# A nine-layer audio tower in fp32: fused norms, attention fronts and MLPs, ternary products in three bf16 parts, expert rows scattered

## The chip, the cores and the metric

The kernel runs on one core of one Trainium2 chip. The metric is the device time of one execution in microseconds. The core has TensorE (PE, matrix products into PSUM banks of 512 fp32 columns), VectorE (DVE), ScalarE (ACT), GpSimd (POOL) and SyncE (SP, which here only issues DMAs). Each has its own queue of instructions; semaphores order them against each other.

## The reference

Sixteen samples become 128 tokens each of 256 channels, 2048 tokens in all. Then eight layers each add their output to `h`, always on a layer norm of `h`:

```python
h = tok(x)
h = h + mlla(layernorm(h))        # linear attention block, then x + fc2(gelu(fc1(ln(x))))
h = h + L0_ffn(layernorm(h))      # relu MLP 256-1024-256, weights rounded to -1, 0, 1
h = h + L1_attn(layernorm(h))     # q, k, v; q and k to unit length; (q * sum(k * v)) @ Wout
h = h + L1_ffn(layernorm(h))      # ternary MLP with a layer norm (gain, bias) of the 1024 hidden values
h = h + L2_attn(layernorm(h))     # softmax attention with rotation, 16 heads
h = h + L2_ffn(layernorm(h))      # a causal attention block, then 8 experts, two per token, 512 slots each
h = h + L3_attn(layernorm(h))     # mamba with quantised products
h = h + L3_ffn(layernorm(h))      # routed attention of 8 experts
```

In the ternary layers a weight is `clip(round(w / (mean|w| + eps)), -1, 1)`. In the expert layer a token's two rows go to slots of its experts (rows beyond 512 are dropped), each expert computes `gelu(x @ W1 + b1) @ W2 + b2`, and the token receives the two results times their gates.

## The kernel before

All activations lie in SBUF with channels on the partitions: `h`, `x`, `a`, `b`, `c`, `d` are [128, 2, 2048] fp32 each (`CC` = 2 halves of the 256 channels), `hid` is [128, 8, 512]. Work goes in `NG` = 4 groups of `G` = 512 tokens (4 samples of 128).

Every step is a `Stage`: a block in which each engine has its own program, with semaphores of its own, and all engines meet at its border. So a layer is a row of stages, one after the other. `layernorm` (L149) sums the two channel halves on POOL (L183), takes the mean with a product with a constant matrix (L171), subtracts it on VectorE (L213), squares on ScalarE (L193), takes the variance by products (L175), Ln and Exp on ScalarE (L197, L199) and scales on VectorE (L219, L225), for all four groups ahead of the products that need it. `dense` (L235) makes 512-column products with an epilogue on ScalarE or VectorE. `mlp` (L302) makes for each group eight up products into four banks, their activation into `hid` (L330), and then the down products (L320); TensorE works all of it in fp32.

`ternary` (L704) is a stage on VectorE for each weight: sum of absolute values, its spread over partitions by a tiny product, comparison with plus and minus half the mean. `gated_sum` (L749) is norm, `dense` for q, k, v, two uncentred norms for the lengths of q and k, a stage of VectorE and POOL for the sums, and `dense` for the output. `absmean_ffn` (L788) is norm, two ternary stages, and one fused stage with up products (L813), GELU (L848), hidden mean (L822) and variance (L830), gain and bias on VectorE (L887, L888) and down products (L838).

`rope_attention` (L1134) and `moe_block` (L1156) each run norm(s), `dense` for q and k, `value_rows` (products with tokens on the output's partitions, L971), `rope` (partner product L911, sine on VectorE L927, cosine on POOL L919, addition L932) and `softmax_attention`, which the change leaves as it is. Then `moe_block` goes on with `dense`, a norm, `route` (top 2 and slots), a stage in which POOL scatters 32 times 128 token rows to `rows_in` in HBM (L1209), `experts` and `combine`. In `experts` TensorE makes for each expert eight transposes of its rows (L1357), 16 up products (L1367), and for each of four blocks of 128 slots a one-row product that brings the bias `b2` (L1377) and eight down products (L1379). VectorE copies the result (L1425) and ScalarE's queue stores it to `rows_out` in slot order. In `combine` POOL gathers each token's two rows (L1452, 32 gathers), VectorE weighs and adds them, TensorE transposes and VectorE adds to `h`.

The weights of a layer are loaded by SP at its first norm (L161). ScalarE's table of functions is loaded by itself when a function needs another, except where `preload_act_table_set` names the set that has both Ln and Exp.

## Time and profile before

| | us |
|---|---|
| median of 3 runs | 2729.55 |
| lowest, highest | 2725.31, 2731.16 |
| the profiled execution | 2722.84 |
| its span | 2721.1 |

In the profile's rows PE is a matrix instruction (an fp32 product is two of them, two passes), PEld a weight load, and "banks" are the PSUM banks. L-numbers are lines of the kernel before. The matmuls are pipelined: the duration of one includes its way through the array, so their rate is read from starts, or from a row that joins many. The granted clock is given as a share of 2.4 GHz: 0.50 is the lower level, 1.2 GHz, and a value between is a mixture in time. A window of the trace gives each engine's busy time in it; the stage borders were taken from the first instructions that waited for the border.

### The profile page before, as it was taken

The page shows a single profiled execution, that of the slowest core. Times are in us where ns is not written, and L with a number is a line of the kernel's source. Part 1 is how long each engine was busy: PE and PEld are TensorE (multiplying, and loading weights), DVE is VectorE, ACT ScalarE, POOL GpSimd, SP SyncE. Part 2 cuts the span into 40 slices and gives each one's busy share as a digit, 9 for nine tenths or more (in the row PEclk, how much of TensorE's full clock was granted, in tenths as well). Part 3 has the DMA queues.
Part 4 walks back from the last instruction along what each step waited for, and adds up shares of the span by engine and source line. Part 5 has one row for each costly group of instructions (what it writes and reads, how often), then busy time and mean ns, then how long its engine had stood idle before and what let it go on. Part 6 is the DMA issues. An engine that isn't in the chain of part 4 may idle for free. (4 is left out here: it accounts for less than half of the span.)

```text
span 2721.1 us, 27760 instructions
## 1 busy us (share of the span) xinstructions
PE 2032.7 (75%) x7846; PEld 1094.0 (40%) x7870; DVE 1375.3 (51%) x2147; ACT 1171.1 (43%) x2797; POOL 608.3 (22%) x464
## 2 busy tenths in 40 slices
PE   5683997985798868786871899934366989987576
PEld 3251443432333434343441466612133555554255
DVE  4356112015444289627752000047876888887534
ACT  3562222143333348424740111114556777876323
POOL 1010000002000142133214000050004988881000
PEclk8896998997898989898995899955656999997787
DMA  2000000000000100000003222130003210200100
GB/s 90 0 0 0 0 31 0 0 16 31 0 0 16 62 1 1 16 0 0 1 1 117 77 93 93 47 94 0 0 3 62 62 33 30 62 1 1 64 16 32
DMA packets 28495, 78.62 MB, mean 29 GB/s; under 512 B 3551, under 2 KB 14312, under 8 KB 24696
## 3 DMA queue, kind: packets, MB, share of 16 engines
q1 hardware_dynamic: 20520, 62.94, 7.1%
q0 software_dynamic: 3072, 8.39, 1.1%
q10 hardware_dynamic: 4802, 6.02, 0.7%
q8 instruction: 53, 0.87, 0.1%
q14 instruction: 48, 0.39, 0.0%
HBM read 62.45 MB, written 14.89 MB: 28 GB/s over the span
## 5 line engine op out<-in xcount | busy, mean ns | idle before, releaser
L1837 PE MATMUL banks<-dbl,consts 128*128 128x512 f32 x512 | 242.6, 597 | 2.1 <-ACT a L1888 1.2
L1089 ACT ACTIVATE hid<-banks,neg 128x128 f32<-128x128 f32 x512 | 180.2, 380 | 140.2 <-DVE neg L1113 121.4
L1937 DVE TENSOR_TENSOR_SCAN hid<-banks,hid 128x1024 f32<-128x1024 f32 x86 | 196.5, 2285 | 20.6 <-ACT banks L1871 15.1
L1881 ACT ACTIVATE dbl<-banks,dbn 128x256 f32<-128x256 f32 x384 | 154.9, 478 | 83.7 <-PE banks L1828 83.7
L183 POOL TENSOR_TENSOR x<-h 128x512 f32<-128x512 f32 x32 | 39.5, 1266 | 621.4 <-POOLq L63 421.2
L1828 PE MATMUL banks<-consts,hid 128*128 128x128 f32 x688 | 100.0, 281 | 41.0 <-DVE hid L1937 23.4
L175 PE MATMUL banks<-hid,consts 128*128 128x512 f32 x240 | 113.6, 629 | 17.5 <-ACT hid L193 17.5
L187 ACT ACT_TABLE_LOAD x15 | 19.2, 1283 | 241.6 <-PEq L63 241.6
L313 PE MATMUL banks<-x,weights 128*128 x256 | 115.0, 608 | 10.4 <-ACTq L325 5.6
L1828 PEld LDWEIGHTS banks<-consts,hid 128*128 128x128 f32 x688 | 81.0, 143 | 94.7 <-DVE hid L1937 52.2
L1379 PE MATMUL banks<-w,hid 128*128 128x256 f32 x512 | 119.1, 386 | 0.0
L247 PE MATMUL banks<-x,weights 128*128 x224 | 105.3, 630 | 16.9 <-ACTq L253 15.4
L1367 PE MATMUL banks<-c,w 128*128 128x512 f32 x256 | 114.1, 604 | 1.4 <-DVE c L1418 1.4
L330 ACT ACTIVATE hid<-banks,vecs 128x512 f32<-128x512 f32 x64 | 44.0, 687 | 164.9 <-PE banks L313 164.9
L1837 PEld LDWEIGHTS banks<-dbl,consts 128*128 128x128 f32 x512 | 88.1, 192 | 66.0 <-issue 62.2
L1089 ACT ACTIVATION_READ_ACCUMULATOR hid<-banks,neg 128x1 f32 x512 | 112.1, 219 | 0.0
L320 PE MATMUL banks<-hid,weights 128*128 128x512 f32 x256 | 111.2, 592 | 0.0
L171 PE MATMUL banks<-x,consts 128*128 128x512 f32 x80 | 59.3, 902 | 61.1 <-POOL x L183 60.8
L1379 PEld LDWEIGHTS banks<-w,hid 128*128 128x128 f32 x512 | 94.6, 190 | 22.2 <-issue 10.6
L1113 DVE TENSOR_REDUCE neg<-banks 128x8 f32<-128x1024 f32 x64 | 78.4, 1225 | 47.1 <-PE banks L1036 31.8
L1922 POOL TENSOR_TENSOR hid<-inv,x 128x1024 f32<-128x1024 f32 x42 | 98.6, 2367 | 7.2 <-PE banks L1828 6.2
L1400 ACT ACTIVATE hid<-banks,vecs 128x512 f32<-128x512 f32 x64 | 44.0, 688 | 130.1 <-PE banks L1367 129.3
(418 smaller groups left out, 4294.0 us busy)
## 6 DMA issues: line engine op xcount, KB each, us to landing
w<-in_moe SPq DMA_DIRECT2D x16, 1024.0 KB
x<-b_rows SPq DMA_DIRECT2D x32, 256.0 KB, 3.2
weights<-in_L_ffn SPq DMA_DIRECT2D x1, 4104.0 KB, 12.6
weights<-in_L_ffn SPq DMA_DIRECT2D x2, 2048.0 KB, 7.7
rows_in<-c SPq DMA_DIRECT2D x2, 2048.0 KB, 9.5
c<-rows_in SPq DMA_DIRECT2D x8, 512.0 KB, 8.9
rows_out<-d ACTq DMA_DIRECT2D x8, 512.0 KB, 9.6
scale<-b_rows SPq DMA_DIRECT2D x16, 256.0 KB, 3.2
```

What stands on the lines that cost most here:

```text
L175: mm = nc.tensor.matmul(var[g], k.const("avg"), sq[:, g * CC + c], start=c == 0, stop=c == CC - 1)
L247: mm = nc.tensor.matmul(banks[m % nb][:], w[:, c, m * P:(m + 1) * P], groups(src[:, c], g), start=c == 0, stop=c == kc - 1)
L313: mm = nc.tensor.matmul(up[m % 4][:], w1[:, c, m * P:(m + 1) * P], groups(src[:, c], g), start=c == 0, stop=c == CC - 1)
L320: mm = nc.tensor.matmul(down[m][:], w2[:, h, m * P:(m + 1) * P], hid[:, h], start=h == 0, stop=h == hc - 1)
L1089: ins = nc.scalar.activation(e[:, c, h * N:(h + 1) * N], src[:, h], ACT.Exp, bias=neg[:, c, h:h + 1], accum_out=tot[:, c, h:h + 1])
L1367: mm = nc.tensor.matmul(ps[2 + m % 4], w1[u][:, c, m * P:(m + 1) * P], xT[u][:, c], start=c == 0, stop=c == CC - 1)
L1379: mm = nc.tensor.matmul(dst, hid[:, m, q * P:(q + 1) * P], w2[u][:, m], start=False, stop=m == HC - 1)
L1828: mm = nc.tensor.transpose(hT[a][:, o:o + P], H[i % NH][:, c, at:at + N], k.const("ident"))
L1837: mm = nc.tensor.matmul(yT[a], k.const("ident"), zT[i % 2][:, 2 * a:2 * a + 2].rearrange("p b m -> p (b m)"), start=n == 0, stop=n == ST - 1)
L1881: ins = nc.scalar.activation(zT[i % 2][:, b], hT[u][:, t * C:(t + 1) * C], ACT.Copy, scale=dbn[:, g * BG + b, ST + n:ST + n + 1])
L1922: v.tensor_tensor(H[i % NH], dx[q % NP], wide(b_wide[n]), ALU.mult).then_inc(s["input_ready"], 1)
L1937: v.tensor_tensor_scan(fold(h), fold(dA[i % 2]), fold(h), 0.0, ALU.mult, ALU.add).then_inc(s["scanned"], 1)
```

## The change

- `Norm` is the layer norm as pieces for one group each (pair, mean, centre, square, var, root, scale), so that other stages can run it between their own steps.
- `normed_mlp` takes the place of `layernorm` and `mlp` in the first MLP and in `L0_ffn`. Group g+1 is normed while group g is computed; the down product of chunk n-8 follows the up product of chunk n. It also brings the next ternary layer's raw weights and rounds them on VectorE into bf16 (`Ternary`), so the `ternary` stages of the two MLP layers are gone.
- With `split`, x and the hidden values are written as three bf16 parts (high, middle, low), and each product with a ternary weight is made as three bf16 matmuls.
- `gated_sum` becomes one stage over steps t: norm of group t, products of group t-1, gate and output of group t-2.
- `absmean_ffn` becomes one stage with norm and splits; the gain is applied with the high part, the root of the variance after the down product, the bias as a small product of its own; means and variances are taken of pairs that POOL adds.
- `attention_front` takes the place of norm(s), `dense`, `value_rows` and `rope`, for both attentions. The first one's output product (`enter`) moves into the second's front. Both layers' weights are loaded ahead.
- Token rows carry four more values (place, two gates, first expert; `ROW` = 260). In `experts` VectorE adds the bias, applies the gate and works out the place of each row, POOL scatters the rows to their token's places in `rows_back`, and `combine` reads that with four plain loads. The loops of `experts` are written out.

The diff, cut to its core:

```diff
+class Norm:
+    def pair(self, pool, j, src, dst):
+        self.nc.gpsimd.tensor_tensor(dst[:, 0], src[:, 0], src[:, 1], ALU.add).then_inc(self.s["paired"], 1)
...
+    def root(self, act, j):
+        scale = self.k.scale[:, j % 4]
+        act.wait_ge(self.s["var_ready"], j + 1)
+        self.nc.scalar.activation(scale, self.var_bank, ACT.Ln, bias=self.k.eps(self.eps)).then_inc(self.s["log_ready"], 1)
+        act.wait_ge(self.s["log_ready"], j + 1)
+        self.nc.scalar.activation(scale, scale, ACT.Exp, scale=-0.5).then_inc(self.s["scale_ready"], 1)
...
+def normed_mlp(k, src, w1, w2, b1, act, finish, gain=None, bias=None, split=False, coming=None, raw=None, turned=None, eps=None):
...
+                def raise_(n):
+                    g, m = n // HC, n % HC
+                    if n >= 2:
+                        pe.wait_ge(s["hidden_ready"], n - 1)
+                    if m == 0:
+                        pe.wait_ge(s["x_low"] if split else s["normed"], g + 1 if split else per * (g + 1))
                     for c in range(CC):
+                        for i in range(3 if split else 1):
+                            moving = xs[:, g % 2, i, c] if split else at(x, g)[:, c]
+                            mm = nc.tensor.matmul(up[n % 2], w1[:, c, m * P:(m + 1) * P], moving, start=c == 0 and i == 0,
+                                                  stop=c == CC - 1 and (i == 2 or not split))
...
+                norm.mean(pe, 0, at(x, 0)), norm.var(pe, 0)
+                for n in range(NSTEP + HC):
+                    g, m = n // HC, n % HC
+                    if g + 1 < NG and m == 1:
+                        norm.mean(pe, g + 1, at(x, g + 1))
+                    if g + 1 < NG and m == 3:
+                        norm.var(pe, g + 1)
+                    if n < NSTEP:
+                        raise_(n)
+                    if n >= HC:
+                        lower(n - HC)
...
+                for n in range(NSTEP + 2):
+                    g, m = n // HC, n % HC
+                    if n < NSTEP:
+                        hidden(n)
+                    if split and 0 <= n - 1 < NSTEP:
+                        high(n - 1)
+                    if split and 0 <= n - 2 < NSTEP:
+                        middle(n - 2)
...
+def gated_sum(k, w):
...
+                for t in range(NG + 2):
+                    if t < NG:
+                        norm.mean(pe, t, at(x, t))
+                    if 1 <= t <= NG:
+                        if t == 1:
+                            pe.wait_ge(s["weights_in"], 16)
+                        pe.wait_ge(s["normed"], CC * t)
+                        for m in range(4):
+                            product(t - 1, m)
+                    if t < NG:
+                        norm.var(pe, t)
+                    if 1 <= t <= NG:
+                        product(t - 1, 4), product(t - 1, 5)
+                        lengths(t - 1)
+                    if t >= 2:
+                        out(t - 2)
...
+def absmean_ffn(k):
...
+                for g in range(NG):
+                    for m in range(HC + 2):
+                        if g + 1 < NG and m < HC:
+                            raise_((g + 1) * HC + m)
+                        if m >= 2:
...
+                            lower(g * HC + m - 2)
...
+                    if g + 1 < NG:
+                        hidden_mean(g + 1)
+                    hidden_var(g)
...
+                for g in range(NG):
+                    if g + 1 < NG:
+                        hidden((g + 1) * HC), hidden((g + 1) * HC + 1)
+                    high(g * HC)
+                    for m in range(HC):
+                        if m + 1 < HC:
+                            high(g * HC + m + 1)
+                        middle(g * HC + m)
+                        if g + 1 < NG and m + 2 < HC:
+                            hidden((g + 1) * HC + m + 2)
+                        square(g * HC + m)
...
+                    if g + 1 < NG:
+                        negative_mean(g + 1)
+                    deviation(g)
...
+def attention_front(k, norms, heads_of, values, q, kk, vn, cos, sin, swap, coming, awaited=None, clear=None, enter=None):
...
+                    if work:
+                        value(g, 0), partner(g, 0), partner(g, 1)
+                    if len(own) > 1:
+                        norm.var(pe, own[1])
+                    if work:
+                        value(g, 1), partner(g, 2), partner(g, 3)
+                    if entering:
+                        into(t, 1)
...
-                    nc.tensor.matmul(dst, k.const("ones")[0:1], b2[u][:], start=True, stop=False)
...
+                def give(e):
...
+                        st.after(v.tensor_tensor(own, ps[6 + t].rearrange("p (q n) -> p q n", q=2), b2[u][:].unsqueeze(1).to_broadcast([P, 2, C]), ALU.add))
+                        for q in range(2):
+                            ins = v.tensor_scalar(own[:, q], own[:, q], gate[:, u, 2 * t + q:2 * t + q + 1], None, ALU.mult)
+                        ins.then_inc(s["out_ready"], 1)
...
+                        nc.gpsimd.indirect_dma_start(out=rows_back, out_offset=bass.IndirectOffsetOnAxis(ap=dest[:, u, q:q + 1], axis=0),
+                                                     in_=yo[u][:, q], in_offset=None).then_inc(sent[u], 16)
```

## Rows read from the trace of the kernel before

**Rows 1.** The page: the span, and each engine's busy time, share and instructions

```profile
PE 2032.7 (75%) x7846; PEld 1094.0 (40%) x7870; DVE 1375.3 (51%) x2147; ACT 1171.1 (43%) x2797; POOL 608.3 (22%) x464
```

**Rows 2.** Windows cut at stage borders; columns stand in the first row

```profile
core 0: us, PE busy (x) PEld busy (x) DVE busy (x) ACT busy (x) POOL busy (x), PEclk, DMA share, GB/s
262.50:397.30 134.80, 124.08 (x280) 54.35 (x280) 24.80 (x40) 38.17 (x54) 4.93 (x4) 0.97 0.00 0
397.30:545.10 147.80, 126.78 (x284) 55.84 (x284) 28.40 (x36) 33.04 (x50) 4.93 (x4) 0.91 0.04 14
545.10:670.90 125.80, 91.74 (x184) 38.73 (x184) 39.41 (x56) 49.06 (x75) 14.33 (x12) 0.82 0.02 9
670.90:875.00 204.10, 173.71 (x380) 72.11 (x380) 94.58 (x148) 70.62 (x101) 4.94 (x4) 0.92 0.03 11
875.00:975.70 100.70, 73.84 (x184) 36.99 (x184) 43.49 (x49) 25.87 (x49) 33.89 (x52) 0.88 0.13 53
...
1103.90:1239.10 135.20, 100.19 (x244) 48.05 (x240) 61.08 (x81) 36.92 (x66) 38.48 (x56) 0.91 0.02 8
...
1504.30:1770.20 265.90, 258.37 (x896) 161.72 (x896) 20.87 (x24) 49.13 (x68) 0.00 (x0) 0.98 0.23 77
1770.20:1820.90 50.70, 11.01 (x32) 4.64 (x32) 19.56 (x48) 0.00 (x0) 31.32 (x32) 0.53 0.39 93
1820.90:2721.10 900.20, 648.26 (x2736) 382.95 (x2744) 657.37 (x972) 532.94 (x1034) 347.77 (x156) 0.81 0.10 30
...
415.40:430.90 15.50, 1.17 (x4) 1.00 (x4) 12.59 (x12) 0.00 (x0) 0.00 (x0) 0.50 0.00 1
```

**Rows 3.** Order of time, TensorE: start us, us, engine, line, operation, count

```profile
297.51 13.90 PE L320 MATMUL banks<-hid,weights 128*128 128x512 f32 x32
...
2542.80 1.04 PE L247 MATMUL banks<-hid,wt 128*128 x4 [0.32 <-DVE h L1635]
```

**Rows 4.** Order of time, ScalarE

```profile
609.41 3.23 ACT L193 ACTIVATE hid<-a 128x512 f32<-128x512 f32 x6
...
737.96 1.28 ACT L863 ACT_TABLE_LOAD   x1
739.26 0.69 ACT L863 ACTIVATE scale<-banks,consts 128x512 f32<-128x512 f32 x1
739.96 1.28 ACT L865 ACT_TABLE_LOAD   x1
...
741.90 1.28 ACT L848 ACT_TABLE_LOAD   x1
```

**Rows 5.** Groups and order of time of the rotation stage, 940 to 976 us

```profile
L919 POOL TENSOR_TENSOR b<-b,consts 128x512 f32 x8 | 12.2, 1544 | 0.0
L932 DVE TENSOR_TENSOR b<-b,scale 128x512 f32 x8 | 11.6, 1484 | 0.0
...
973.98 1.29 DVE L932 TENSOR_TENSOR b<-b,scale 128x512 f32 x2
```

**Rows 6.** Order of time, the norm ahead of the ternary MLP

```profile
407.25 0.69 ACT L197 ACTIVATE scale<-banks,consts 128x512 f32<-128x512 f32 x1 [0.73 <-PE banks L175]
```

**Rows 7.** DMA issues: KB each, median us from issue to landing

```profile
weights<-in_L_ffn SPq DMA_DIRECT2D x1, 4104.0 KB, 12.6
...
rows_in<-b,to_row POOLq DMA_INDIRECT x32, 2.4
```

**Rows 8.** One of POOL's 32 scatters, and the last copy of the experts

```profile
1462.08 0.96 POOL L1209 DMA_INDIRECT rows_in<-b,to_row  x1 [0.30 <-issue]
...
1769.43 0.69 DVE L1425 COPY d<-banks 128x512 f32<-128x512 f32 x1 [7.78 <-PE banks L1379]
```

**Rows 9.** Order of time, TensorE, one block of an expert

```profile
1529.34 0.69 PE L1377 MATMUL banks<-b,consts 1*128 1x256 f32 x2
1529.96 3.72 PE L1379 MATMUL banks<-w,hid 128*128 128x256 f32 x16
1533.61 0.69 PE L1377 MATMUL banks<-b,consts 1*128 1x256 f32 x2
```

More of the change, by code:

```diff
@@ new lines, in normed_mlp, with _ @@
+def normed_mlp(k, src, w1, w2, b1, act, finish, gain=None, bias=None, split=False, coming=None, raw=None, turned=None, eps=None):
+    nc, ps, hid, x, HC = k.nc, k.ps, k.hid, k.x, 8
+    at = lambda ap, g: ap[:, :, g * G:(g + 1) * G]
+    NSTEP = NG * HC
+    per = CC * (1 if bias is None else 2)
+    up, down = ps[2:4], lambda g, m: ps[4 + 2 * (g % 2) + m]
+    xs, hs = split_buffers(k) if split else (None, None)
+    with ExitStack() as ctx:
+        gamma = k.sb(ctx, "gamma", [P, 6])
+        rest = k.sb(ctx, "rest", [P, 3, G]) if split else None
+        with Stage(k, "weights_in", *NORM, *TERNARY, "up_ready", "hidden_ready", "down_ready", "finished", "consumed", "x_high", "x_rest",
+                   "x_middle", "x_low", "high", "rest_ready", "middle", "low", "step") as s:
+            norm = Norm(k, s, squares=k.sq)
+            tern = Ternary(k, s, ternary_halves(raw, turned), eps, gamma) if raw is not None else None
+            @s.block.sync
+            def _(sp):
+                if raw is not None:
+                    sp.dma_start(raw, coming).then_inc(s["raw_in"], 16)
+                    sp.wait_ge(s["raw_in"], 16)
+            @s.block.tensor
+            def _(pe):
+                def raise_(n):
[4 more added lines that the diff above has]
+                        pe.wait_ge(s["x_low"] if split else s["normed"], g + 1 if split else per * (g + 1))
@@ L345, with _ @@
+            @s.block.gpsimd
+            def _(pool):
+                for g in range(NG):
+                    norm.pair(pool, g, at(src, g), at(x, g))
 WIN, KW = 22, 45
@@ new lines, in add @@
+                def add(g):
+                    for m in range(CC):
+                        dve.wait_ge(s["out_ready"], CC * g + m + 1)
+                        own = at(h, g)[:, m]
+                        nc.vector.scalar_tensor_tensor(own, ps[6 + m], k.vec("L1_attn_bout", m), own, ALU.add, ALU.add).then_inc(s["h_done"], 1)
+                for t in range(NG + 2):
+                    if t < NG:
+                        norm.centre(dve, t, at(h, t), at(x, t))
+                    if t >= 2:
+                        gate(t - 2)
+                    if t < NG:
+                        norm.scale(dve, t, at(x, t))
+                    if t >= 2:
+                        add(t - 2)
@@ L802, in absmean_ffn @@
-    up, mean, var, down = ps[0:4], ps[4], ps[5], ps[6:8]
-    first, second = range(HC // 2), range(HC // 2, HC)
-    with Stage(k, "up_ready", "up_free", "hidden_ready", "paired", "mean_ready", "centred", "squared", "squares_used", "log_done",
-               "scale_ready", "step", "hidden_scaled", "down_ready", "down_free") as s:
-        @s.block.tensor
-        def _(pe):
-            def make(g, ms):
-                for m in ms:
-                    if g * HC + m >= 4:
-                        pe.wait_ge(s["up_free"], g * HC + m - 3)
+    part = C / (HC * P)
@@ new lines, in lower @@
+                def lower(n):
+                    g, m = n // HC, n % HC
+                    if m == 0 and g >= 2:
+                        pe.wait_ge(s["finished"], CC * (g - 1))
+                    pe.wait_ge(s["low"], n + 1)
+                    for c in range(CC):
+                        for i in range(3):
+                            mm = nc.tensor.matmul(down(g, c), w2[:, m, c * P:(c + 1) * P], hs[i][:, m], start=m == 0 and i == 0,
+                                                  stop=m == HC - 1 and i == 2)
+                    mm.then_inc(s["consumed"], 1)
@@ new lines, in hidden_mean @@
+                def hidden_mean(g):
+                    last = min(g + 2, NG)
+                    pe.wait_ge(s["centred"], CC * last)
+                    if g:
+                        pe.wait_ge(s["minus_ready"], g)
+                    for i in range(4):
+                        pe.wait_ge(s["hidden_paired"], 4 * g + i + 1)
+                        mm = nc.tensor.matmul(norm.mean_bank, k.const("avg"), pairs[:, i], start=i == 0, stop=i == 3)
+                    mm.then_inc(s["hidden_mean"], 1)
```

1224 lines of the change are left out of this document (909 added, 315 removed).

## The prediction

> **What bounds the kernel now.** I read first the busy line of the page, then a table of windows cut at the stage borders, then the order of time inside each stage. The busy line alone misleads: TensorE is busy for 75% of 2721.1 us, yet it is idle or cold in many places [rows 1]. The windows show that there is no single bound [rows 2]. The three MLPs and the experts run at 0.91 to 0.98 of the TensorE clock and almost wholly on TensorE. The ternary stage (15.5 us) is VectorE alone, the combine stage (50.7 us) has TensorE busy for 11 us, the gated layer and the two attention fronts have TensorE busy for 73%, 73% and 74%. The last 900.2 us (mamba, the last layer, the output) are not touched. So the change can win in two ways: less TensorE work, where TensorE is the bound, and overlap, where stages run one after the other.
>
> **Unit prices.** An fp32 matmul over 512 columns is two passes. 32 passes take 13.90 us, less the tail of the last, so a pass is 0.429 us and a matmul 0.86 [rows 3]. A bf16 pass: four in 1.04 us; if the last shows its own 0.215 and the 0.17 by which an fp32 row of 32 exceeds 32 starts, the starts lie 0.22 apart [rows 3]. I take 0.215 at 2.4 GHz (half of 0.429), so three bf16 parts cost 0.645 in place of 0.86. ScalarE: six independent squares in 3.23 us, 0.54 each; from a bank with a bias 0.69 alone, 0.60 in a row [rows 4]. VectorE: two in 1.29, so 0.62 each, and 1.24 for 1024 columns, of which I take 1.1 where one instruction replaces two [rows 5]. A switch of ScalarE's table is 1.28, and Ln, then Exp, then Gelu is three loads, 3.84 us [rows 4].
>
> The Trainium skill, page ScalarE: Activation LUTs, section What ACT_TABLE_LOAD costs, puts a switch at about 2.66 us with a drain. The trace disagrees: the Ln begins 1.30 us after its load began [rows 4]. By the page the 23 loads of the new gated-norm MLP would cost 32 us more than I count.
>
> **The change, part by part.** (Stage times before: [rows 2].)
>
> 1. *First MLP with its norm*, 134.8 us. All 280 passes stay. The norm of group 0 is still a chain ahead: in the norm before the ternary MLP (start 397.3) the first Ln comes at +10, with four groups' means ahead of it [rows 6]. In the new order only group 0's passes run: pair and cold mean to +3.9 (estimate), centre and square to 5.8, four cold variance passes to 8.7, loads, Ln and Exp to 12.6, scale and bias to 14.8. Then 256 x 0.429 = 109.8, three further norms of six passes 7.7, cold start 1.7, last finish and border 3.5: 137.5, so **+3**. Here the overlap wins nothing, since the norm's TensorE work (10.3 us) moves into a TensorE-bound loop. ScalarE (12 us of 30 a group) and the weights' ternary steps on VectorE (about 12 us in all) are hidden.
>
> 2. *Ternary MLP*, 147.8 us with norm and ternary stage. The ternary stage (15.5) is gone. Entry: 12.4 + scale 1.3 + four splitting operations of 1024 columns 4.4 = 18.4. First group: no down product yet, so ScalarE sets the pace: per chunk Relu 0.60, high 0.54, middle 0.54 = 1.68, and once a group 7.1 (two squares, Ln, Exp, two splits, two loads): 20.6. Groups 2 and 3: twelve bf16 passes a chunk, 2.58, x8 + norm 2.6 = 23.2 each; group 4 20.6. Tail of eight down chunks 10.3, finish and border 2.1; stalls of x_low behind ScalarE about 3. Sum 121.4: **-26**. ScalarE is at 20.6 and VectorE at 16 to 20 a group beside TensorE's 23.2: all three are close, the weak point of this part.
>
> 3. *Gated layer*, 125.8 us. 184 passes as before, 79 us. Entry 10.3 (one preload, so no switches), cold ramp 2.5, passes 73, then the last group's chain with nothing to hide it: two roots, two scalings of 1024, product and sum, POOL twice (1.54 each at most [rows 5]), of which 5.4 lie past the last product, the last eight passes cold 6.9, add and border 1.3. Sum 99.4: **-26**.
>
> 4. *Gated-norm MLP*, 204.1 us. TensorE falls from 380 passes to 384 bf16 (82.6 us), 32 of means and variances (pairs are now summed by POOL for both; 27.5), norms 10.3 and a small bias product 1.6: 122. But ScalarE per chunk is Gelu 0.50 (no bias operand), high with gain 0.60, middle 0.54, square 0.54 = 2.2; x8 17.6, norm and split 4.6, mean and deviation 2.0, six loads 7.7: 31.8 us for each of groups 0 and 1, 23.4 for group 2. At each group's turn stands a chain that nothing hides: low part 0.8, down 1.3, hidden mean 3.6, during which ScalarE waits 5.2; then the hidden variance, 2.9 more. So 39.9 + 39.9 + 31.5. Before them entry 18.6, eight chunks 14, bias and mean 3.5: 36. After them 13.4 + 12.9. Sum 173.6; for VectorE operations held up by POOL I add 6: 180, **-24**.
>
> 5. *Front of the first attention*, 100.7 us. Entry 11, VectorE's memset of 4096 columns costing about 1 of it; ramp 2.5; 114 passes 48.9 and the value rows 14.1, cosines and additions of the last group 4: 80.5, **-20**. The zeros are now 8.4 MB; at 12.6 us for 4 MB [rows 7] that is 26 us, hidden by the front and the attention behind. The weights of both layers (2 MB, about 6 us by the same row) are there before they are wanted at +11.
>
> 6. *Second front with the output product before it*, 135.2 us. 176 passes 75.5 and values 14.1 = 89.6; three steps of fill of about 5, 10 and 13 us, a 2 us gap where POOL's pairing waits for the entering of group 3, tail 4, some TensorE work falling into the fill: 109, **-26**.
>
> 7. *Route and scatter*: four small VectorE steps, +0.3. Rows are 1040 bytes instead of 1024. The trace has no such row; POOL sets the pace at 0.96 + 0.30 us [rows 8]. Ends: nothing, and 36 us if each waited for its landing of 2.4 us [rows 7] in place of 1.26. I take 0, since POOL's cost is per row, not per byte.
>
> 8. *Experts*, 265.9 us. 32 blocks lose a one-row bias product: block 4.27 us, of which 0.62 from bias to product [rows 9], and about 0.08 for the switch. 32 x 0.7 = **-22** (20 to 27). VectorE's bias, gate and aim (about 5 us an expert) and POOL's four scatters (5) lie beside 28 us of TensorE. The scatter's wait stands ahead of `take` and `give` only after 14 us, when it is long done.
>
> 9. *Combine*, 50.7 us. From the last product: add and two scalings 1.5, two scatters 2.2, landing 2.4, border 1; loads of 4 MB 12.6 [rows 7]; sums, transposes, additions of the last half 6; border 0.6. That is 26 from 1769.4 against 51.5 [rows 8]: **-25**.
>
> Sum: 3 - 26 - 26 - 24 - 20 - 26 + 0.3 - 22 - 25 = -166. The profiled execution took 2722.84 us (span 2721.1), which gives 2557. The median of the three runs, 2729.55, is 6.7 above it, and the lowest 2.5; I forecast **2558 us**.
>
> **Rivals.**
>
> *A. Neighbours get in each other's way.* In the rotation stage a VectorE addition of two SBUF operands takes 1.48 us beside POOL and 0.65 without, and POOL's own 1.54 [rows 5]. In part 4 all three VectorE operations of a chunk have two such operands, and POOL now pairs all the time. If all 24 of a group were held up, VectorE would need 24 x 1.48 + 5 = 40 us, and with the turn 48 a group instead of 40: +25. The same waits, and those between the near-equal engines of part 2, may take another 25 in parts 2, 3, 5 and 6. That gives 2608. Against it: the pair without POOL at the end of that same stage took 1.29 for two, so only what really meets POOL is hit. The Trainium skill, page SBUF — State Buffer, section Who interferes with whom, calls this an exclusive lock between VectorE (two SBUF inputs) and a GpSimd operation that reads SBUF; by that rule, the trace agrees, and the sum of both (20 + 10 us a group) still lies under ScalarE's 32.
>
> *B. The clock.* TensorE in parts 2 and 4 waits for ScalarE; in the ternary stage, with it idle, the granted clock is at the lower level, 0.50 [rows 2]. If half of the bf16 work ran at 1.2 GHz: 82 us more TensorE, of which ScalarE's slack covers half, +40: 2598.
>
> *C. Slower than before.* If the five steps of a chunk (activation, high, rest, middle, low) ran one after the other with the products instead of overlapping, a chunk in parts 2 and 4 would take 3.6 + 2.6 = 6.2 us instead of 2.6 to 4: at most +170, just 2728. It decides above 6.3 us a chunk. Against it: the lags of one and two chunks and the rings of three and two buffers in the code.
>
> *D. More is won.* If the stages' stalls are fewer (turns of part 4 hidden, ramps shorter) and the bias products go with 0.84 each, another 25: 2533. A second cause: Ln and Exp, two loads of 1.28 us in the rows [rows 4], may share one in the new order; six fewer in part 4 are 8 us.
>
> **How the numbers follow.** Forecast (within 25 us) 0.52, A 0.25, B 0.08, D 0.12, C 0.03. The range reaches over A and D with the bounds of parts 7 and 8: 2520 to 2615. No change that can be measured is within 0.2% (5 us); only C comes near. Faster 0.97, same 0.01, slower 0.02.
>
> **What would show it.** Right: bf16 passes 0.215 apart; stages of about 137, 121, 99, 180, 80, 109, 244 and 26 us; in part 4 ScalarE the busiest with waits of 5 and 3 us on the mean and variance; an expert every 29 us; no ternary stage. Wrong: VectorE operations of 1.4 us in part 4, a clock of 0.5 to 0.7 in parts 2 and 4, scatter calls over 1.3 us, or an expert above 30 us.

## The result and the profile after

The changed kernel takes 2662.2 us (median of 4 runs, 2661.7 to 2662.5) against 2729.7 for the kernel before beside it: a ratio of 0.976, 95% interval 0.9745 to 0.9782. It is faster, by 67.5 us where 172 were forecast, and 47 us above the upper end of the range. The profiled execution took 2661.95 us, span 2660.2. The windows of the changed kernel, cut at the stage borders (columns as in [rows 2]):

```profile
263.20:282.50 19.30, 12.54 (x24) 5.23 (x24) 13.60 (x24) 11.02 (x17) 4.93 (x4) 0.85 0.00 0
282.50:427.40 144.90, 129.53 (x282) 55.61 (x282) 36.79 (x48) 44.30 (x58) 4.93 (x4) 0.91 0.05 16
427.40:553.50 126.10, 100.73 (x401) 42.71 (x410) 77.08 (x104) 81.61 (x128) 4.93 (x4) 0.91 0.04 15
553.50:655.20 101.70, 85.42 (x184) 36.47 (x184) 35.09 (x40) 45.05 (x65) 13.07 (x12) 0.92 0.03 10
655.20:877.20 222.00, 145.92 (x479) 57.39 (x488) 110.93 (x142) 123.51 (x184) 52.98 (x36) 0.87 0.00 0
877.20:967.30 90.10, 73.56 (x184) 36.84 (x184) 36.01 (x49) 26.28 (x49) 29.56 (x52) 0.88 0.28 118
967.30:1098.00 130.70, 103.44 (x928) 57.20 (x928) 110.55 (x162) 98.14 (x544) 33.23 (x32) 0.94 0.00 1
1098.00:1224.40 126.40, 102.74 (x240) 48.93 (x240) 57.91 (x80) 36.05 (x65) 35.38 (x56) 0.91 0.00 0
1224.40:1491.30 266.90, 161.55 (x1132) 90.50 (x1148) 146.48 (x290) 113.53 (x566) 72.29 (x68) 0.81 0.09 33
1491.30:1728.40 237.10, 231.74 (x832) 154.26 (x832) 36.38 (x117) 45.26 (x65) 28.76 (x30) 0.98 0.25 92
1728.40:1756.10 27.70, 6.28 (x32) 5.24 (x32) 10.99 (x15) 0.00 (x0) 1.92 (x2) 0.65 0.41 161
1756.10:2660.20 904.10, 650.72 (x2736) 384.07 (x2744) 657.45 (x972) 532.46 (x1034) 347.42 (x156) 0.81 0.10 30
```

Beside [rows 2] and the forecast (us):

| part | before | forecast | after | miss |
|---|---|---|---|---|
| 1 first MLP with its norm | 134.8 | 137.5 | 19.3 + 144.9 | +26.7 |
| 2 ternary MLP | 147.8 | 121.4 | 126.1 | +4.7 |
| 3 gated layer | 125.8 | 99.4 | 101.7 | +2.3 |
| 4 gated-norm MLP | 204.1 | 180 | 222.0 | +42 |
| 5 first front | 100.7 | 80.5 | 90.1 | +9.6 |
| 6 second front with output product | 135.2 | 109 | 126.4 | +17.4 |
| attentions and route (two windows) | 128.2, 265.2 | +0.3 | 130.7, 266.9 | +3.9 |
| 8 experts | 265.9 | 243.9 | 237.1 | -6.8 |
| 9 combine | 50.7 | 25.7 | 27.7 | +2.0 |
| the untouched rest | 900.2 | 900.2 | 904.1 | +3.9 |

The misses add up to 105.7, and the execution is 105 above its forecast of 2557. Nine tenths lie in three places: part 4, which is 18 us slower than before; part 1, where a whole norm that I had counted out still runs; and the two fronts.

*Part 1.* The first window above is the old norm. The diff exchanges only the call of the MLP. The call of the norm ahead of it stays, and the fused stage takes the same norm of the same tensor again and writes it to the same place. The second window is 7.4 us too long, and the order of time shows where (idle time before an instruction and what ended it stand in brackets):

```profile
305.29 5.31 PE L458 MATMUL banks<-x,weights 128*128 128x512 f32 x12
...
307.91 1.28 ACT L282 ACT_TABLE_LOAD   x1
309.21 0.69 ACT L282 ACTIVATE scale<-banks,consts 128x512 f32<-128x512 f32 x1
309.91 1.28 ACT L284 ACT_TABLE_LOAD   x1
311.21 0.63 ACT L284 ACTIVATE scale<-scale 128x512 f32<-128x512 f32 x1
311.86 1.28 ACT L499 ACT_TABLE_LOAD   x1
...
313.89 8.42 PE L458 MATMUL banks<-x,weights 128*128 128x512 f32 x12 [3.29 <-ACT hid L499]
```

ScalarE goes to Ln, Exp and back for the second group's norm. In the first group no down product is there to fill TensorE's queue, so it stands for 3.3 us, and the next twelve passes take 8.4 us instead of 5.2: they run at the lower level (granted clock 0.50 from 315 to 319).

*Part 4.* What ScalarE waited for in its three long groups:

```profile
ACT a L1296 <- PE banks L1218: 19.6, 10, 4.1
ACT minus L1300 <- PE banks L1241: 18.2, 3, 7.7
ACT hid L1296 <- PE banks L1218: 5.7, 3, 3.1
```

The first and third rows, 25.3 us, had no term in my sum: Gelu waits for an up product. The second row is the wait for a hidden mean. Its three are the one at the stage's entry (3.3) and two turns of a group; the third turn lies just behind that window. The turns by themselves:

```profile
742.74 0.60 ACT L1300 ACTIVATE minus<-banks 128x512 f32<-128x512 f32 x1 [7.22 <-PE banks L1241]
795.45 0.60 ACT L1300 ACTIVATE minus<-banks 128x512 f32<-128x512 f32 x1 [7.66 <-PE banks L1241]
840.27 0.60 ACT L1300 ACTIVATE minus<-banks 128x512 f32<-128x512 f32 x1 [7.16 <-PE banks L1241]
```

I had forecast 5.2 each; they are 7.3 on average. The other half of the story is that VectorE's instructions are longer than the 0.68 and 0.75 us that they take with POOL quiet (k3 below):

```profile
L1389 DVE TENSOR_TENSOR c<-rest,b 128x512 bf16<-128x512 f32 x31 | 29.6, 957 | 0.0
L1385 DVE SCALAR_TENSOR_TENSOR rest<-hid,vecs,b 128x512 f32<-128x512 f32 x16 | 16.0, 998 | 21.4 <-ACT b L1307 21.4
```

*Fronts.* At each group's border TensorE waits for POOL, whose queue has the pairing behind the four cosine products:

```profile
906.04 2.49 POOL L1811 TENSOR_TENSOR b<-b,consts 128x512 f32<-128x512 f32 x2 [0.94 <-PE banks L1666]
908.49 1.26 POOL L253 TENSOR_TENSOR x<-h 128x512 f32<-128x512 f32 x1
909.80 1.46 PE L259 MATMUL banks<-x,consts 128*128 128x512 f32 x2 [2.98 <-POOL x L253]
911.05 8.44 PE L1648 MATMUL banks<-x,weights 128*128 128x512 f32 x16
```

2.98 us idle, and again the passes behind it are slow (16 in 8.4 us; they would take 6.9). The first front has two such borders of 3.0 us, the second four, of 3.1 to 4.0 us.

### The profile page after: what moved, and what is told of

The parts are those of the page before. It is cut to its first block and busy times, and to the rows that moved or that the text cites. A ratio compares the mean times of both kernels' runs of the same rounds, so it can differ in the third digit from the quotient of the medians.

```text
span 2660.2 us, 27067 instructions
## 1 busy us (share of the span) xinstructions
PE 1967.4 (74%) x8024; PEld 1067.4 (40%) x8066; DVE 1458.5 (55%) x2286; ACT 1280.3 (48%) x2967; POOL 651.3 (24%) x500
## 5 line engine op out<-in xcount | busy, mean ns | idle before, releaser
L2208 PE MATMUL banks<-a,w 128*128 128x512 f32 x256 | 112.8, 600 | 1.3 <-DVE a L2248 1.3
L2218 PE MATMUL banks<-w,hid 128*128 128x256 f32 x512 | 112.6, 381 | 0.8 <-ACT hid L2238 0.8
L253 POOL TENSOR_TENSOR x<-h 128x512 f32<-128x512 f32 x20 | 25.0, 1266 | 310.7 <-issue 283.4
L2808 DVE TENSOR_TENSOR_SCAN weights<-banks,weights 128x1024 f32<-128x1024 f32 x42 | 96.0, 2286 | 7.8 <-ACT banks L2742 7.8
L2248 DVE COPY a<-banks 128x1024 f32<-128x1024 f32 x8 | 9.8, 1225 | 145.5 <-PE banks L2197 145.5
L2742 ACT ACTIVATE banks<-a,A 128x508 f32<-128x508 f32 x128 | 83.5, 698 | 5.0 <-DVE banks L2827 5.0
L1229 PE MATMUL banks<-b,tern 128*128 128x512 bf16 x126 | 45.6, 448 | 52.5 <-DVE c L1389 52.3
L292 DVE SCALAR_TENSOR_TENSOR x<-x,scale 128x512 f32<-128x512 f32 x40 | 25.9, 689 | 106.6 <-ACT scale L284 106.6
L2742 ACT ACTIVATE banks<-b,A 128x508 f32<-128x508 f32 x128 | 83.7, 700 | 0.0
```

The source lines that it names most:

```text
L1229: mm = nc.tensor.matmul(down(g, c), w2[:, m, c * P:(c + 1) * P], hs[i][:, m], start=m == 0 and i == 0, stop=m == HC - 1 and i == 2)
L2208: mm = nc.tensor.matmul(ps[2 + m % 4], w1[e % 2][:, c, m * P:(m + 1) * P], xT[e % 2][:, c], start=c == 0, stop=c == CC - 1)
L2218: mm = nc.tensor.matmul(dst, hid[:, m, q * P:(q + 1) * P], w2[e % 2][:, m], start=m == 0, stop=m == HC - 1)
L2742: ins = nc.scalar.activation(t(dA[i % 2][:, c]), t(groups(delta[ch], g)), ACT.Exp, scale=A[:, ch * ST + n:ch * ST + n + 1])
L2808: v.tensor_tensor_scan(fold(h), fold(dA[i % 2]), fold(h), 0.0, ALU.mult, ALU.add).then_inc(s["scanned"], 1)
```

## The experiments

Differences below are between medians, against k0_again. The kernel before took 2724.5 us beside k0, k5, k6 and k7, and 2725.6 beside the others, so the others are compared with 2661.6 + 1.1 = 2662.7. The gated-norm MLP is measured from POOL's first pairing in it to the first pairing of the front behind it, which is 224.2 us in the changed kernel.

### The changed kernel again: k0_again

No edit.

> The changed kernel again, as the reference for the runs beside it on this chip: 2655 to 2664 by every theory, the gated-norm MLP at 222 to 228 us (the kernel without the extra norm had 227.7 in it with the same instructions, at a granted clock of 0.85 instead of 0.87).

2661.60 us. The gated-norm MLP is 224.2 again and its groups turn at the same tenths of a microsecond.

### The extra norm out: k1_no_norm

```diff
         dwconv3(k, d, a, taps2, k.vec("L0_attn_cpe2_b"))
-        layernorm(k, a, x, gain=k.vec("L0_attn_norm2_g"), bias=k.vec("L0_attn_norm2_b"))
```

> The separate norm ahead of the first MLP, whose result the fused stage writes again, is taken out of the changed kernel; the output stays the same. If that stage lies on the path for all of its 19.3 us (its window in the profile of the changed kernel, 263.2 to 282.5), the time falls from 2662.2 to 2643. Rival: it also covered the load of the ternary layer's weights or warmed TensorE for the entry of the next stage; then 2 to 5 us come back and the time is 2645 to 2648.

2647.66 us, 15 less. The first pairing of the MLP starts at 265.21 instead of 283.21: 18.0 us. The norm did lie on the path. The number is within the rival's, but not for its reason: the entry behind is not slower (MLP 144.0 after 144.8). What comes back comes 370 us later: 3.5 us in the gated-norm MLP, whose instructions are the same (see the last section). It starts 18.5 us earlier and ends 15.0 earlier, and nothing more is lost behind it.

### A lag of three chunks: k2_lag3

```diff
-                    for m in range(HC + 2):
+                    for m in range(HC + 3):
...
-                        if m >= 2:
-                            if g == 1 and m == 2:
+                        if m >= 3:
+                            if g == 1 and m == 3:
                                 pe.wait_ge(s["bias_step"], 5)
-                            lower(g * HC + m - 2)
+                            lower(g * HC + m - 3)
```

> In the gated-norm MLP the down product of a chunk is queued on TensorE three chunks behind the up products instead of two. Theory: the loop runs round a cycle through two chunks (middle copy on ScalarE, low part on VectorE, down product, up product of four chunks later, Gelu, square, high copy, middle copy: 0.54 + 0.8 + 1.3 + 1.3 + 0.5 + 0.54 + 0.6 and some 0.8 of hops, 6.4 us per two chunks, 7.3 beside POOL), because an up product stands behind a down product in TensorE's queue. With three chunks a turn of it costs no more, so a chunk falls from 3.2 to 3.7 us to about 2.4, at ScalarE's own pace: 8 to 12 us a group in two groups and some in the first chunks of the third, time 2642 to 2650. Rival (VectorE held up by POOL, or ScalarE itself, sets the pace): no change, 2660 to 2664.

2648.24 us, 14.5 less; the stage goes from 224.2 to 209.4. In the first group Gelu started at 699.59, 705.03, 710.57 and 716.08 before, 5.5 us a chunk, and now at 700.47, 702.60, 707.17, 709.30 and 711.43: 2.13 a chunk, with one norm in between, where the prediction had 2.2. ScalarE's waits in the three groups:

```profile
ACT minus L1300 <- PE banks L1241: 20.4, 3, 8.6
ACT scale L282 <- PE banks L276: 4.8, 2, 4.6
...
ACT a L1296 <- PE banks L1218: 3.8, 4, 2.1
```

In the changed kernel one turn of the cycle looks like this:

```profile
700.94 0.61 PE L1229 MATMUL banks<-b,tern 128*128 128x512 bf16 x2 [3.16 <-DVE c L1389]
...
702.65 2.34 PE L1218 MATMUL banks<-d,tern 128*128 128x512 bf16 x5 [0.22 <-issue]
...
705.03 0.60 ACT L1296 ACTIVATE a<-banks 128x512 f32<-128x512 f32 x1 [3.21 <-PE banks L1218]
```

An up product (L1218) stands behind a down product (L1229), which needs VectorE's low part of a chunk whose middle copy ScalarE has only just made. So most of the 25.3 us of waits for up products came from the order of TensorE's queue: 3.8 are left. The stage lost less than that, since other waits grew; the three turns now take 25.6 us instead of 22.0. Ten of the 14.8 us come from the first group (48.8 to 39.2), 1.6 from the second and 3.6 from the third. The size expected for the cycle (6.4 to 7.3 us per two chunks) was too low for the worst stretch (11 us), in part because of the clock: from 699.6 to 716.1 the mean granted clock is 0.79, and an up product behind the stop takes 2.3 us or more instead of 1.46. With the lag of three it is at the upper level from 700.5 to 711.4.

### POOL's pairings made small: k3_small_pool

```diff
-                        mm = nc.tensor.matmul(norm.mean_bank, k.const("avg"), pairs[:, i], start=i == 0, stop=i == 3)
+                        mm = nc.tensor.matmul(norm.mean_bank, k.const("avg"), hid[g % 2][:, 2 * i], start=i == 0, stop=i == 3)
...
-                    nc.gpsimd.tensor_tensor(pairs[:, i], hid[g % 2][:, 2 * i], hid[g % 2][:, 2 * i + 1], ALU.add).then_inc(s["hidden_paired"], 1)
+                    nc.gpsimd.tensor_tensor(pairs[:, i, 0:8], hid[g % 2][:, 2 * i, 0:8], hid[g % 2][:, 2 * i + 1, 0:8], ALU.add).then_inc(s["hidden_paired"], 1)
...
-                    nc.gpsimd.tensor_tensor(own, own, squares[:, 2 * i + 1], ALU.add).then_inc(s["squares_paired"], 1)
+                    nc.gpsimd.tensor_tensor(own[:, 0:8], own[:, 0:8], squares[:, 2 * i + 1, 0:8], ALU.add).then_inc(s["squares_paired"], 1)
```

> POOL's sums of pairs in the gated-norm MLP, of hidden chunks and of squares, cover 8 of the 512 columns, and the mean is taken of every second chunk without the pairing: this leaves the other half of mean and variance out, TensorE's work is the same. If VectorE being held up by POOL sets the pace (rest and low part at 0.95 to 0.99 us on average against 0.7 alone, 24 operations a group), the loops lose 6 us a group and the ends of the groups 1.2 for the last pair twice: 2635 to 2642. If the cycle through TensorE's queue sets the pace, only the low part's excess, once in two chunks, and the ends of the groups go: 2650 to 2656.

The kernel leaves half of the hidden mean and variance out. 2646.84 us (its four runs spread from 2641.4 to 2650.2, and the one profiled, 2650.0, is near the upper end), the stage 209.2: 15 less, between the two expectations. VectorE's groups:

```profile
L1389 DVE TENSOR_TENSOR c<-rest,b 128x512 bf16<-128x512 f32 x32 | 21.9, 683 | 0.3 <-ACT b L1311 0.2
L1385 DVE SCALAR_TENSOR_TENSOR rest<-hid,vecs,b 128x512 f32<-128x512 f32 x16 | 12.0, 747 | 21.0 <-ACT b L1307 21.0
```

0.96 and 1.00 us fall to 0.68 and 0.75. VectorE's busy time falls by 17.5 us in a stage where it was busy for half of the time, and the stage is 15 us shorter. The edit also makes POOL's own pairings short, and at the turns TensorE waits for these: ScalarE's waits for the hidden mean fall by 3.0 us. So up to 15 us are VectorE's, and this run does not part the two.

### Both together: k10_lag3_small_pool

The diffs of the last two together.

> The lag of three chunks and POOL's small pairings together (these leave half of the hidden mean and variance out, as before). Each alone took 15 us from the gated-norm MLP (224 to 209). If they are two independent costs (the order of TensorE's queue; VectorE held up by POOL), together they give 27 to 30 less, the stage at 194 to 197 us and the time at 2630 to 2636. If both only loosen the same cycle, together they give hardly more than one, 17 to 21: stage 203 to 207, time 2640 to 2645.

2628.92 us, the stage 188.5: 35.7 below 224.2, where the two alone gave 14.8 and 15.0. They are two costs, not one cycle loosened twice. But the sum is 6 us more than 29.8 and lies beyond both expectations, in the stage and in the time. The excess is in the second group: each edit alone takes 1.6 us from its 52.7, with TensorE's granted clock at 0.83, and both together 8.5, with the clock at 0.88. With both gone the stage is 8.5 us from the forecast of 180.

### One table load for Ln and Exp: k4_preload

```diff
                 def deviation(g):
+                    nc.scalar.preload_act_table_set("natural_log_exp_and_others")
                     a.wait_ge(s["squares_used"], 4 * (g + 1))
```

and the same line ahead of each Ln of the norms in the three MLPs.

> In the three MLPs ScalarE's set of tables with both Ln and Exp is loaded ahead of each Ln by hand, so that Ln and Exp need one load of 1.28 us instead of two. 16 loads of 1.28 us go, of which those at the stages' entries (3), at the first group's root of each stage (3) and at the turns of the gated-norm MLP (4) lie on the path, and the two inside its loops in part: about 11 x 1.28 = 14 us, 2648; no less than 2642. Rival: a load takes its place each time (the set is loaded twice, or the load by hand comes late): 2660 to 2664.

2649.23 us, 13.5 less: the first MLP 141.9 (144.8), the ternary one 124.2 (127.7), the gated-norm one 217.9. At the first turn:

```profile
737.30 1.28 ACT L1321 ACT_TABLE_LOAD   x1
...
740.12 0.69 ACT L1323 ACTIVATE rstd<-banks,consts 128x512 f32<-128x512 f32 x1 [1.54 <-PE banks L1254]
740.84 0.63 ACT L1325 ACTIVATE rstd<-rstd 128x512 f32<-128x512 f32 x1
741.48 1.28 ACT L1299 ACT_TABLE_LOAD   x1
```

The first load lies under the wait for the variance; Exp follows Ln without one. 12 loads go (2, 4 and 6 in the three stages), not the 16 that I expected, and the time is worth 10 or 11 of them: nearly every load that goes was on the path.

### The order in the fronts: k5_front

```diff
+                for j in steps[0]:
+                    pair(j)
                 for t in range(LAG + NG + 1):
                     g = t - LAG
-                    for j in steps[t]:
+                    for j in steps[t + 1] if t + 1 < len(steps) else []:
                         pair(j)
```

and `into(t, 1)` on TensorE moved ahead of the first `value`, `entered(t, 1)` on VectorE ahead of the first `scale`.

> In both attention fronts POOL pairs the channels of the next group before it multiplies by the cosines of the present one, and the second half of the entering product is issued two steps earlier on TensorE and VectorE. Theory: each group border of the fronts costs TensorE 3.0 to 4.0 us of idle time, because the pairing stands behind the cosines in POOL's queue, and 1.5 to 2 us more at the lower clock after it: 2 borders in the first front, 5 in the second: 7 x 5 = 35 us at most, of which in the second front half stays, since there the pairing also waits for VectorE: 15 to 25 us less than the changed kernel. Rival: the pairing at another time holds up VectorE's additions, or the next wait is as late: 0 to 5 us.

2642.13 us, 19.5 less. The two fronts, each from its first work to the first instruction of the attention behind it, in the changed kernel and here:

```profile
879.70:968.70 89.00, 73.56 (x184) 36.84 (x184) 35.06 (x51) 25.00 (x48) 29.57 (x53) 0.88 0.27 115
1098.10:1225.80 127.70, 102.74 (x240) 48.92 (x240) 58.47 (x82) 36.04 (x65) 35.38 (x56) 0.90 0.00 0
```

```profile
878.70:957.90 79.20, 69.71 (x184) 35.70 (x184) 35.76 (x51) 24.78 (x48) 29.68 (x53) 0.93 0.31 129
1087.30:1203.70 116.40, 96.41 (x240) 46.44 (x240) 63.40 (x82) 35.84 (x65) 37.28 (x57) 0.95 0.00 0
```

-9.8 and -11.3 us. TensorE's busy time falls by 10.2 for the same matmuls: half of the gain is clock.

### Fillers in TensorE's stop: k6_fill

```diff
+                    if n == 6 and not split:
+                        for _ in range(4):
+                            nc.tensor.matmul(ps[6], k.const("avg"), at(x, 0)[:, 0], start=True, stop=True)
                     if n < NSTEP:
                         raise_(n)
```

> In the first MLP four products of 512 columns whose result nobody reads are put on TensorE in front of the seventh up product, where it waits 3.3 us for ScalarE's switch to Ln, Exp and back to Gelu. They take the time in which it would wait. If the idle stretch is what makes the clock fall (granted 0.50 from 313.9 to 319.8 in the changed kernel), the slower passes behind it go, and the stage is 3 to 4 us shorter: time 3 to 4 below the changed kernel. Rival: the fall has another cause; then nothing, or 0.2 us more.

2661.65 us: nothing in the total. But the stage does what was expected, 141.8 against 144.8 us, with the granted clock at the upper level where it had fallen:

```profile
299.00:308.00 9.00, 9.00 (x22) 3.97 (x22) 1.29 (x2) 4.49 (x7) 0.00 (x0) 1.00 0.01 2
308.00:318.00 10.00, 10.00 (x24) 4.30 (x24) 6.59 (x6) 6.41 (x8) 0.00 (x0) 1.00 0.00 0
```

So the slow passes did follow from the idle stretch. The 3 us are lost again, and 2 more, in the gated-norm MLP (229.5 instead of 224.2), 230 us later, with unchanged instructions.

### The variance out of the turn: k7_lag3_turn

```diff
+                        if g and m == 1:
+                            hidden_var(g - 1)
...
-                    hidden_var(g)
+                hidden_var(NG - 1)
...
+                        if g and m == 0:
+                            deviation(g - 1)
                         square(g * HC + m)
```

(on ScalarE likewise, `deviation(NG - 1)` behind the last group).

> To the lag of three chunks in the gated-norm MLP comes a second edit: the variance of a group's hidden channels and its Ln and Exp are taken after the next group's first two up products instead of at the turn. With the lag alone the groups take 39.2, 51.1, 41.2 and 36.8 us (from one negative mean to the next, then to the end), the first of them without a variance at its turn. Theory: the variance, 3.6 us on TensorE while ScalarE waits, and two table loads make 7.5 of the 12 us by which the second group is longer; half or more of it is then hidden: second group 43 to 47, third 34 to 38, sum 8 to 14 us below the lag alone. Rival: the four last additions of the group before on VectorE make those 12 us, then the sum falls by under 4.

2645.71 us, 15.9 less, of which 1.4 are beyond the lag alone. The groups took 39.2, 51.2, 41.6 and 35.5 us: the second did not move, so my theory of the 12 us falls, and the gain is of the rival's size. The order of time in it shows instead two stretches in which ScalarE runs a chain of Ln and Exp (4.3 and 6.4 us) while VectorE, and then TensorE, run dry, and four last additions of the group before on VectorE, behind which a centring of 1.75 us beside POOL keeps ScalarE waiting:

```profile
754.63 2.41 DVE L1429 SCALAR_TENSOR_TENSOR h<-out,b,h 128x512 f32<-128x512 f32 x2
...
756.45 1.71 POOL L1468 TENSOR_TENSOR pairs<-hid 128x512 f32<-128x512 f32 x1
756.97 1.75 DVE L1382 TENSOR_TENSOR a<-a,minus 128x512 f32<-128x512 f32 x1
...
758.75 0.72 ACT L1309 ACTIVATE b<-a,vecs 128x512 bf16<-128x512 f32 x1 [3.68 <-DVE a L1382]
```

How much each of the two costs was not measured apart.

### The norm's variance earlier: k9_lag3_var

```diff
-                        if g + 2 < NG and m == 6:
+                        if g + 2 < NG and m == 4:
                             norm_var(g + 2)
```

> To the lag of three chunks in the gated-norm MLP: TensorE takes the variance of the norm of the group after next two chunks earlier. Theory: ScalarE, which works in order, comes to that norm's Ln 2 to 4 us before its variance is there (4 matmuls, 3.2 us at the lower clock), and nothing behind it can go on, neither high nor middle copies, so that VectorE and TensorE run dry as well; this is a part of the waits that the prediction left out, and in the two groups that hold such a norm it goes: 4 to 8 us below the lag alone (2648). Rival: the stop is only moved, 0 to 2 us.

2645.12 us, 3.1 below the lag alone, the stage 207.1 (209.4): between the expectation and its rival. The groups are 41.3, 47.8, 40.2 and 36.8 us: the second gains 3.4 and the first loses 2.1. Since this stage moves by up to 6 us with no change of its own, it stays open how much of this is the edit's.

### A delay in front of the stage: k12_delay

```diff
+    with Stage(k, "idle") as s:
+        @s.block.vector
+        def _(dve):
+            nc.vector.memset(x[:], 0.0).then_inc(s["idle"], 1)
     with ExitStack() as ctx:
         pairs, squares = k.sb(ctx, "pairs", [P, 4, G])
```

> A stage of its own with one VectorE memset of 4096 columns (3.5 us and its borders) is put in front of the gated-norm MLP of the changed kernel, whose instructions stay as they are. The stage took 224.2 us in three profiles that reached it with the same work behind them, 227.7 without the extra norm, 229.5 with the fillers. If the granted clock in it depends on when it begins, the stage now takes another length again, 226 to 230, and the time is 2668 to 2673. If only the work before counts, it stays at 224 and the time is 2666 to 2668.

2668.67 us. The stage starts 3.1 us later behind the layer before it and takes 230.4 instead of 224.2. The changed kernel, then this one:

```profile
655.50:879.70 224.20, 145.92 (x479) 57.39 (x488) 112.44 (x143) 124.79 (x185) 52.98 (x37) 0.86 0.01 2
```

```profile
658.40:888.80 230.40, 152.98 (x488) 59.14 (x488) 112.13 (x143) 124.81 (x185) 53.85 (x37) 0.83 0.01 2
```

ScalarE's and VectorE's busy time are the same; TensorE's is up and its granted clock down. So the stage's length changes with no change of its own instructions. This run alone does not show that the start does it: the added stage also lengthens TensorE's stop ahead of its first matmul (7.2 us instead of 4.0). In k1 and k6 that stop is as before, and the length changes too.

### All edits that keep the output: k11_best

The diffs of k1, k2, k4, k5, k7 and k9 together.

> All edits that keep the output together: no extra norm (18), lag of three chunks (15), variance at the turn deferred (2), variance of the norm earlier (0 to 6), one table load for Ln and Exp (12), order in the fronts (20). If they add up: 67 to 73 below the changed kernel, 2588 to 2595. If the gains of one stage overlap or the clock takes some back, as it did with the fillers: 2595 to 2605.

2589.67 us (2586.3 to 2593.8), ratio 0.950 of the kernel before, interval 0.948 to 0.951: 73 us less than the changed kernel, within the first expectation. The gains add up and a little more: measured one by one they sum to 67. The 6 us between are of the size by which the gated-norm MLP moves by itself. The extra norm is gone, the first MLP takes 141.3, and its gated-norm MLP and the first front are these:

```profile
633.00:829.30 196.30, 142.53 (x488) 56.70 (x488) 113.77 (x143) 117.20 (x179) 52.01 (x37) 0.87 0.01 3
829.30:909.90 80.60, 70.32 (x184) 36.16 (x184) 35.47 (x51) 24.78 (x48) 29.64 (x52) 0.92 0.30 125
```

## Why the prediction was wrong, part by part

Two kinds of step failed: a norm was taken for replaced that still runs, and in the fused stages a group's time was summed from busy times while the waits between the engines' queues, and the slow passes behind each stop, had no term or too small a one. The unit prices held: in the ternary MLP a chunk of twelve bf16 passes takes 2.59 us from one up product to the next (485.04 to 487.63), where the forecast had 2.58.

1. *First MLP.* Two steps failed. "The first MLP with its norm, 134.8" took the norm for replaced; the diff leaves its call where it was. That is 19.3 us in the profile, 18.0 when taken out. And "ScalarE (12 us of 30 a group) is hidden" is true of the groups that have down products to fill with, not of the first: a stop of 3.3 and 3.2 at the lower clock. k4 and k6 each give 3 of them back.
2. *Ternary MLP.* -22 instead of -26. From one group's first up product to the next, the first group takes 24.3 us (469.83 - 445.54) for my 20.6, the second 26.3 for 23.2, the third 24.4; entry and end are as forecast. The first group again has a stop of 3.7 us behind ScalarE's switch to Ln and Exp, with slow passes after it. k4, with one load fewer there, gives 3.5 us of the stage back. So the first group's table switches weighed more than the near-equal busy times that I had called the weak point; a stop of 2.0 us for the squares in the second group was not taken apart.
3. *Gated layer.* 101.7 for 99.4.
4. *Gated-norm MLP.* The counts were near: ScalarE is busy for 31.9 us in the second group, as my 31.8 said, and for 23.7 in the third (23.4). The stage has 20 table loads, not 23. The step that failed is making a group's time out of that sum plus two waits at its turn (39.9, 39.9 and 31.5). The groups took 48.8, 52.7 and 44.8, 35 us more. I had summed engines and never followed one chunk round the four queues. Followed, it gives a ring (middle copy, low part, down product, up product, Gelu), and it is worth 15 us by k2. The turns' first wait, 7.3 us for 5.2, is another 6. The last group and its tail took 37.0 for 13.4 + 12.9: its order of time has the Ln, the Exp and their loads of the group before ahead of its first copies (6.0 us), and ScalarE waits 3.2 us in it while VectorE adds that group to `h`. The six for VectorE held up by POOL should have been up to 15 (k3), and not in the ring alone: of the 15 us by which ScalarE's waits fell, 4.8 were for VectorE's remainders (`rest`, L1385), 3.0 at the turns, 3.0 for the norm's variance and 2.9 for up products. Rival A named this mechanism; its share in part 4 was 25, so it was too large, while the order of the queue was in no rival at such a size. Rival C's picture did occur in part, at 5.5 us a chunk for three chunks in a row and at 4.2 to 5.3 in the next group, never for all 64. Where VectorE and POOL meet, a centring took 1.75 us for 0.68 (k7, 756.97); but POOL was busy for only 53 of the stage's 222 us, not all the time as the rival had it. The Trainium skill, page SBUF — State Buffer, section Who interferes with whom, says that a VectorE instruction with two inputs in SBUF contends with a GpSimd one that reads SBUF; by that rule, the trace agrees. I had held such delays only against a sum of busy times, and that was the error. Both costs gone, 8.5 us stay over a forecast that held 6 for POOL; they were not taken apart, and TensorE's lower clock is in them (139.6 us busy in k10 for my 122).
5. and 6. *Fronts.* "A 2 us gap where POOL's pairing waits" stood in part 6 for one group. The gap is at six borders, 3.0 to 4.0 us each, and the passes after it are slow. Without it the first front takes 79 to 81 us, which is the forecast of 80.5. The second takes 116 for 109. Its three fills, gap and tail come to 34 us, of which the forecast took some 15 off for overlap without working that out; in k5 its TensorE still waits 5.6 us for POOL's pairing and 6.6 for VectorE's scaling.
7. *Route and scatter.* 1.4 us above the forecast, nothing of the 36 that were the upper bound for the longer rows: a call still takes 0.96 + 0.30 us. That the cost goes by the row is not shown, since a call has as many rows as before.
8. *Experts.* -29 for -22. The forecast took 0.7 from each of 32 blocks. Four blocks now run in one row of 14.08 us, 3.48 a block where it was 4.27, so 0.79 went from each, 25 us in all. Where the other 3.5 us come from was not taken apart.
9. *Combine.* 27.7 for 25.7.

Rival B (the clock) asked for +40. The mean granted clock was 0.91 in part 2 and 0.87 in part 4, not the 0.5 to 0.7 that would have shown it. In the stretches read here the clock falls after a stop of TensorE and costs as a second half of it (k5, k6). In part 4 it is more than that: 3.5 to 6 us come and go with the clock while the instructions stay. Rival D's second cause is right in its premise: Ln and Exp can share a load. But the new order does not do it; it takes the line of k4, and is then worth 13 us in three stages.

## What to carry to other kernels

When stages are fused, don't add up an engine's busy time: write down the order of each queue and follow one chunk through all of them, for the first group too, where half of the filling work is missing. An instruction that the next group's first step needs must stand in its queue ahead of the present group's last steps. And a change that moves a step into a fused stage must be read for the old call as well: what is not deleted in the diff still runs.

## What the runs showed of the hardware

The length of a stage with many short stops is not fixed by its own instructions. The gated-norm MLP, with unchanged instructions, took 224.2 us in the three profiles that reached it with the same lengths behind them (start at 654.5, 655.5 and 656.4), 227.7 (start 637.0), 229.5 (651.0) and 230.4 (658.4). ScalarE's busy time was 124.8 us in each; TensorE's rose from 145.9 to 149.7, 150.9 and 153.0, with the mean granted clock at 0.86, 0.85, 0.84 and 0.83. The last three stand on one profile each. In k6 and k12, which start 7.4 us apart, its groups have the same lengths within 0.4 us, so the lengths are not random. What sets them, the start or TensorE's work before it, is not shown. It means that 3 us won in front of such a stage can be lost in it (k6), and that an edit in it that is worth less than about 6 us can't be judged by one kernel.

A stop of TensorE can cost up to twice its length. In the first MLP it is 3.3 us idle, then 8.4 us for 12 passes that take 5.2 at the upper level; at a front's border it is 3.0 us idle, then 1.5 us more for 16 passes. Work that nobody needs, put into the first of these stops, took its second half away (k6).
